# Quantised feed-forward: input rows scaled and rounded by GpSimd, last block of the inner width padded to 128 columns

## The edit

GpSimd scales and rounds the inputs of pairs 2 to 7; VectorE keeps the block maxima and their reciprocals (`f_xstat`), and all of pairs 0 and 1. `fh`'s last block is filled up with zeros to 128 columns, and so are the rows of the down weights, so that all six blocks have one shape. Two semaphores of loads are merged into one.

```diff
-        fs = sb("fs", [P, 2, 2 * D // BLK], F32, ffn)
+        fs = sb("fs", [P, 2, 2, 2 * D // BLK], F32, ffn)
-        fh = sb("fh", [P, 2, INTER], F32, ffn)
+        fh = sb("fh", [P, 2, len(FI) * P], F32, ffn)
...
+            def f_xstat(p):
+                wait(dve, fs_["xnorm"], p + 1)
+                wait(dve, fs_["xq"], p - 1)
+                s = fs[:, p % 2]
+                ch.link(dve.tensor_reduce(s[:, 0], fx[:, :].rearrange("p (g k) -> p g k", k=BLK), AX.X, ALU.max, apply_absolute_value=True))
+                ch.link(dve.tensor_scalar(s[:, 0], s[:, 0], 1.0 / 6.0, 1e-12, ALU.mult, ALU.max))
+                dve.reciprocal(s[:, 1], s[:, 0]).then_inc(fs_["xstat"], 1)
...
                 if t % 2 == 0 and t + 4 < TILES:
-                    f_xscale(t // 2 + 2)
-                if t % 2 and t + 3 < TILES:
-                    f_xround(t // 2 + 2)
+                    f_xstat(t // 2 + 2)
                 f_hround(t, t % 2)
...
+            pool.memset(fh[:, :, INTER:], 0.0).then_inc(fw["zero"], 1)
+            def f_xquant(p):
+                s = fs[:, p % 2]
+                blocks = lambda a: a.rearrange("p (g k) -> p g k", k=BLK)
+                pool.wait_ge(fs_["xstat"], p - DVE_PAIRS + 1)
+                wait(pool, fs_["xq"], p)
+                ch.link(pool.tensor_scalar(s[:, 1], s[:, 1], TIES_DOWN, None, ALU.mult))
+                ins = pool.tensor_tensor(blocks(fa[:, :]), blocks(fx[:, :]), bcast(s[:, 1], 2, BLK), ALU.mult)
+                ins.then_inc(fs_["xscaled"], 1)
+                wait(pool, fs_["xmag"], p + 1)
+                ch.link(pool.tensor_scalar(fm[:, :], fm[:, :], MAGIC, None, ALU.max))
+                ch.link(pool.tensor_tensor(fa[:, :], fa[:, :], fm[:, :], ALU.add))
+                ch.link(pool.tensor_tensor(fa[:, :], fa[:, :], fm[:, :], ALU.subtract))
+                wait(pool, fs_["xt"], 2 * (p - 1))
+                pool.tensor_tensor(blocks(fn[:, p % 2]), blocks(fa[:, :]), bcast(s[:, 0], 2, BLK), ALU.mult).then_inc(fs_["xq"], 1)
+            for p in range(DVE_PAIRS, PAIRS):
+                f_xquant(p)
...
-                        act.activation(dst[:, par, 4], ps[:, bank, 0:P], ACT.Copy)
-                        r = FI[5][1]
-                        ins = act.activation(dst[0:r, par, 5], ps[0:r, bank, P:2 * P], ACT.Copy)
+                        ins = act.activation(dst[:, par, 4:6].rearrange("p j n -> p (j n)"), ps[:, bank, 0:2 * P], ACT.Copy)
...
-                        c, r = FI[j]
-                        ins = open_transpose(ps[0:r, 4 + g, (j - 4 * g) * P:(j - 4 * g + 1) * P], fh[:, par, c:c + r], j == 4 * g)
+                        at = slice((j - 4 * g) * P, (j - 4 * g + 1) * P)
+                        ins = open_transpose(ps[:, 4 + g, at], fh[:, par, j * P:(j + 1) * P], j == 4 * g)
...
-                    less(ps[:, 5, 0:P], fhT_hi[:, par, 4])
-                    r = FI[5][1]
-                    ins = less(ps[0:r, 5, P:2 * P], fhT_hi[0:r, par, 5])
+                ins = less(ps[:, 4 + g, 0:len(tiles) * P], fhT_hi[:, par, tiles[0]:tiles[-1] + 1].rearrange("p j n -> p (j n)"))
...
-                    ins = three(ps[:, 6, 0:D], fhT_hi[0:r, par, j], fhT_lo[0:r, par, j], wd_hi[0:r, j], wd_lo[0:r, j],
+                    ins = three(ps[:, 6, 0:D], fhT_hi[:, par, j], fhT_lo[:, par, j], wd_hi[:, j], wd_lo[:, j],
```

More of the change, by code:

```diff
@@ L71 @@
 TIES_DOWN = 1.0 - 2.0 ** -22
+DVE_PAIRS = 2
 CREDIT = 4
@@ L315, in build @@
         ld = {n: sem(f"ld_{n}") for n in
-              "const x0 x1 ctx k v q w1 w2 bias gu up d wg rank eb".split()}
+              "const x0 x1 ctx k v q w1 w2 bias gu up d gate eb".split()}
         stored = sem("stored")
@@ L342, in build @@
         fw = sems("fw", "zero ratio mag quant wt hi less lo")
-        fs_ = sems("f", "xnorm xmag hmag xscaled xq xt xhi xl xlo gate gu silu prod scaled hq ht hthi hl htlo down res")
+        fs_ = sems("f", "xnorm xmag hmag xstat xscaled xq xt xhi xl xlo gate gu silu prod scaled hq ht hthi hl htlo down res")
         rt = sems("r", "const xn xt full logit logits_out gates prob both rank spread picked rows meta")
@@ L443, in _ @@
             barrier(sp, 6)
-            sp.dma_start(wg_e[:, :, :], I["L1_ffn_gate"].rearrange("(k p) e -> p k e", p=P)).then_inc(ld["wg"], 16)
-            sp.dma_start(rank[:, :], I["c_rank"]).then_inc(ld["rank"], 16)
+            sp.dma_start(wg_e[:, :, :], I["L1_ffn_gate"].rearrange("(k p) e -> p k e", p=P)).then_inc(ld["gate"], 16)
+            sp.dma_start(rank[:, :], I["c_rank"]).then_inc(ld["gate"], 16)
             sp.dma_start(eb1[:, :, :], I["L1_ffn_b1_cols"].rearrange("p (e f) -> p e f", f=FH)).then_inc(ld["eb"], 16)
@@ L756, in f_xscale @@
                 wait(dve, fs_["xq"], p)
-                f_ratio(fx[:, :], fa[:, :], fs[:, :, :]).then_inc(fs_["xscaled"], 1)
+                f_ratio(fx[:, :], fa[:, :], fs[:, p % 2]).then_inc(fs_["xscaled"], 1)
+            def f_xstat(p):
[5 more added lines that the diff above has]
+                dve.reciprocal(s[:, 1], s[:, 0]).then_inc(fs_["xstat"], 1)
             def f_xround(p):
@@ L761, in f_xround @@
                 wait(dve, fs_["xt"], 2 * (p - 1))
-                f_round(fn[:, p % 2], fa[:, :], fm[:, :], fs[:, :, :]).then_inc(fs_["xq"], 1)
+                f_round(fn[:, p % 2], fa[:, :], fm[:, :], fs[:, p % 2]).then_inc(fs_["xq"], 1)
             def f_prod(t, par):
@@ L769, in f_prod @@
                 two = lambda a: a.rearrange("p (b n) -> p b n", b=2)
-                dve.tensor_tensor(two(fh[:, par]), two(fth[:, par]), ps[:, 2:4, 0:IH], ALU.mult).then_inc(fs_["prod"], 1)
+                dve.tensor_tensor(two(fh[:, par, 0:INTER]), two(fth[:, par]), ps[:, 2:4, 0:IH], ALU.mult).then_inc(fs_["prod"], 1)
             def f_scale(t, par):
@@ L774, in f_scale @@
                 wait(dve, fs_["hq"], t)
-                f_ratio(fh[:, par], fha[:, :], fhs[:, :, :]).then_inc(fs_["scaled"], 1)
+                f_ratio(fh[:, par, 0:INTER], fha[:, :], fhs[:, :, :]).then_inc(fs_["scaled"], 1)
             def f_hround(t, par):
                 wait(dve, fs_["hmag"], t + 1)
-                f_round(fh[:, par], fha[:, :], fhm[:, :], fhs[:, :, :]).then_inc(fs_["hq"], 1)
+                f_round(fh[:, par, 0:INTER], fha[:, :], fhm[:, :], fhs[:, :, :]).then_inc(fs_["hq"], 1)
             def f_residual(t):
@@ L797, in f_step @@
                     moments(t - 1)
-            for p in range(2):
+            for p in range(DVE_PAIRS):
                 f_xscale(p)
@@ L829, in _ @@
             dve.wait_ge(rt["logit"], TILES)
-            dve.wait_ge(ld["rank"], 16)
+            dve.wait_ge(ld["gate"], 32)
             E3 = lambda a: a[:, :, :]
@@ L1057, in _ @@
             pool.tensor_scalar(shift1[:, :], shift1[:, :], -1.0, None, ALU.mult).then_inc(rs[1], 1)
-            barrier(pool, 4)
+            pool.wait_ge(rs[1], 2)
+            for w in (wd_hi, wd_lo):
+                ins = pool.memset(two_parts(w[INTER % P:, len(FI) - 1]), 0.0)
+            ins.then_inc(fw["zero"], 1)
+            pool.wait_ge(fw["zero"], 2)
+            barrier(pool, 4)
+            pool.memset(fh[:, :, INTER:], 0.0).then_inc(fw["zero"], 1)
[15 more added lines that the diff above has]
+                f_xquant(p)
             inverse_deviation(2, 1, last=EARLY)
@@ L1695, in f_hlow @@
                 wait(pe, fs_["hthi"], 2 * t + g + 1)
-                if g == 0:
-                    ins = less(ps[:, 4], fhT_hi[:, par, 0:4].rearrange("p j n -> p (j n)"))
-                else:
-                    less(ps[:, 5, 0:P], fhT_hi[:, par, 4])
-                    r = FI[5][1]
-                    ins = less(ps[0:r, 5, P:2 * P], fhT_hi[0:r, par, 5])
+                tiles = range(4 * g, min(4 * g + 4, len(FI)))
+                ins = less(ps[:, 4 + g, 0:len(tiles) * P], fhT_hi[:, par, tiles[0]:tiles[-1] + 1].rearrange("p j n -> p (j n)"))
                 ins.then_inc(fs_["hl"], 1)
@@ L1706, in f_down @@
                 wait(pe, fs_["res"], t)
-                for j, (_, r) in enumerate(FI):
+                for j in range(len(FI)):
                     if j == 4:
                         wait(pe, fs_["htlo"], 2 * t + 2)
-                    ins = three(ps[:, 6, 0:D], fhT_hi[0:r, par, j], fhT_lo[0:r, par, j], wd_hi[0:r, j], wd_lo[0:r, j],
+                    ins = three(ps[:, 6, 0:D], fhT_hi[:, par, j], fhT_lo[:, par, j], wd_hi[:, j], wd_lo[:, j],
                                 j == 0, j == len(FI) - 1)
@@ L1734, in f_step @@
                     f_down(t - 1, now)
+            pe.wait_ge(fw["zero"], 3)
             for t in range(2):
@@ L1772, in _ @@
                 if t == 1:
-                    pe.wait_ge(ld["wg"], 16)
+                    pe.wait_ge(ld["gate"], 32)
                 r_transpose(t)
```

## The computation

```python
def fp4_quant_dequant(x):                       # blocks of 16 along the last dim
    scale = max(max(abs(xb)) / 6.0, 1e-12)
    xn = xb / scale
    q = GRID[searchsorted(MID, abs(xn))] * sign(xn) * scale   # 0 .5 1 1.5 2 3 4 6
def fp4_linear(x, w): return einsum('bsk,nk->bsn', quant(x), quant(w))

def ffn(x, w_gate, w_up, w_down):               # 256 -> 704 -> 256
    h = silu(fp4_linear(x, w_gate)) * fp4_linear(x, w_up)
    return fp4_linear(h, w_down)
x = x + tanh(g_ffn[0]) * ffn(layernorm(x), ...)
```

## Where the time went without the edit

| | |
|---|---|
| median of three runs | 722.7 us |
| span of the profiled execution | 722.9 us |
| TensorE busy | 588.9 us (81%) |
| VectorE busy | 529.4 us (73%) |
| ScalarE busy | 344.7 us (48%) |
| GpSimd busy | 272.9 us (38%) |
| first and last product of the inner row (`fh`, L770) | 245.5 and 376.8 us |
| granted TensorE clock, 250 to 380 us | 1.00 |

### Its profile

One profiled execution on the slowest core, in us unless ns is written; L12 is line 12 of the kernel. 1 busy time (PEld: TensorE's weight loads), 2 busy tenths in 40 slices (PEclk: granted clock), 3 DMA queues, 4 the chain that ended last, 5 costly groups with the idle time before them and its releaser, 6 DMA issues.

```text
span 722.9 us, 15609 instructions
## 1 busy us (share of the span) xinstructions
PE 588.9 (81%) x5546; PEld 522.2 (72%) x5546; DVE 529.4 (73%) x1114; ACT 344.7 (48%) x869; POOL 272.9 (38%) x282
## 2 busy tenths in 40 slices
PE   5569999899527899999975899998824999999950
PEld 4268999699513778888864799997622899999940
DVE  6668888578995699999883688987588455445537
ACT  3646676432125444454432567765320655555520
POOL 2757777700200000000010368887323455555420
PEclk9569999999855899999997799999955999999995
DMA  8010000030000000000000400000480222222229
GB/s 236 25 44 2 2 3 2 8 115 0 1 0 0 1 1 1 1 1 1 0 1 22 155 2 3 2 3 1 149 319 22 64 77 78 78 74 82 67 80 306
DMA packets 27731, 36.69 MB, mean 51 GB/s; under 512 B 4156, under 2 KB 22397, under 8 KB 27530
## 3 DMA queue, kind: packets, MB, share of 16 engines
q1 hardware_dynamic: 23914, 25.48, 11.0%
q0 software_dynamic: 3744, 10.23, 4.6%
HBM read 26.39 MB, written 9.31 MB: 49 GB/s over the span
## 4 chain that ended last, share of the span: by engine, by line
PE 35%; DVE 22%; issue 4%; DMA 2%; ACT 2%; POOL 1%; SPq 1%; POOLq 0%; DVEq 0%; ACTq 0%
PE ps L1422 9%; PE ps L1423 8%; PE ps L1424 8%; PE ps L1537 3%; PE ps L1826 2%; PE ps L1522 2%; DVE fhs L712 2%; DVE fh L770 2%; DVE x_sb L949 2%; DVE fha L721 1%; DVE fh L722 1%; DVE fha L720 1%; PE ps L1803 1%; DVE fhs L714 1%; DMA el_w<-in_L_ffn_W_dram 1%
## 5 line engine op out<-in xcount | busy, mean ns | idle before, releaser
L979 POOL TENSOR_TENSOR rstd<-mv,eps_col 128x4 f32<-128x4 f32 (+3 forms) x9 | 1.8, 203 | 258.9 <-DVE mv L489 258.9
L1016 POOL TENSOR_TENSOR p_lo<-prob,p_hi 128x616 f16<-128x616 f32 x64 | 87.2, 1363 | 4.0
L478 DVE CAST ehT_hi<-ehid 128x512 fp32r<-128x512 f32 x39 | 16.7, 427 | 61.9 <-ACT ehid L1399 61.9
L1010 POOL CAST p_hi<-prob 128x616 f16<-128x616 f32 x64 | 44.6, 697 | 44.6 <-ACT prob L1171 44.5
L1080 POOL DMA_INDIRECT y_rows<-rn,dst_row x39 | 38.7, 991 | 55.9 <-DVE rn L930 55.9
L1171 ACT ACTIVATE prob<-prob 128x616 f32<-128x616 f32 x64 | 45.9, 718 | 27.5 <-DVE prob L602 27.5
L1179 ACT ACTIVATE pT<-ps 128x512 f32<-128x512 f32 (+1 forms) x96 | 46.7, 521 | 24.0 <-PE ps L1522 23.9
L602 DVE TENSOR_TENSOR prob<-ps,smax 128x308 f32<-128x308 f32 x128 | 55.3, 473 | 2.2
L1076 POOL DMA_INDIRECT rn<-x_rows,src_row x39 | 39.6, 1016 | 36.9 <-DVE dst_row L895 25.3
L597 DVE TENSOR_REDUCE smax<-ps 128x8 f32<-128x616 f32 x64 | 50.5, 789 | 0.7 <-PE ps L1424 0.7
L1385 ACT ACTIVATE eh<-ps 128x512 f32<-128x512 f32 x39 | 23.3, 597 | 55.2 <-PE ps L1424 55.2
(11 more groups left out here) (299 smaller groups left out, 2001.3 us busy)
## 6 DMA issues: line engine op xcount, KB each, us to landing
el_w<-in_L_ffn_W_dram SPq DMA_DIRECT2D x16, 512.0 KB, 7.8
eh_w<-y_rows SPq DMA_DIRECT2D x16, 256.0 KB, 6.0
x_sb<-in_x_dram SPq DMA_DIRECT2D x4, 512.0 KB, 7.8
x_rows<-rn SPq DMA_DIRECT2D x4, 512.0 KB, 9.9
out_dram<-x_sb SPq DMA_DIRECT2D x16, 128.0 KB, 4.0
stage<-in_L_xattn_W_dram SPq DMA_DIRECT2D x2, 512.0 KB, 3.9
eb<-in_L_ffn_b_dram SPq DMA_DIRECT2D x1, 1024.0 KB, 9.2
w<-in_L_ffn_w_down_dram SPq DMA_DIRECT2D x1, 704.0 KB, 6.1
```

Of the source, the lines that this page charges most:

```text
L1010: pool.tensor_copy(p_hi[:, t % 2, c], prob[:, t % 2, c]).then_inc(s["hi"], 1)
L1016: pool.tensor_tensor(p_lo[:, t % 2, c], prob[:, t % 2, c], p_hi[:, t % 2, c], ALU.subtract).then_inc(s["lo"], 1)
```

## Measured

Change in run time: +0.66%.

| | before | changed |
|---|---|---|
| median | 723.06 us (722.56 to 724.39, 4 runs) | 728.99 us (727.92 to 729.93, 4 runs) |
| ratio | | 1.0066, 95% interval 1.0039 to 1.0093 |
| span of the profiled execution | 722.9 us | 727.8 us |
| device time of that execution | not on record | 729.93 us |
| GpSimd busy | 272.9 us | 323.2 us |

The change costs 5.9 us: slower, clear of noise, inside the forecast range and 3 us above the forecast of 726. A later comparison of the same two kernels, with ten runs of the changed one, gave 1.0042 (1.0021 to 1.0064).

The account below looks back on a forecast made before the run. VectorE was taken to bound tiles with input work only just, above a loop of 8.51 us, with GpSimd's passes locking against VectorE's. 722.7 + 4.3 (six slower pairs) - 1 (last tiles) = 726 us, range 717 to 731.

Parts of the forecast that it names:

- The bound: Loop over tiles: VectorE bounds tiles with input work only just; behind it a loop of 8.51 us; undisturbed pair 16.6 us.
- The lock: GpSimd passes and two-input SBUF VectorE operations exclude each other for whole instructions; a pair takes 17.9 to 18.8 us.
- the last tiles: The four last tiles of the stage, forecast to give back about 1 us.
- the sign: Whole kernel: forecast slower, chance 0.57, against 0.23 faster and 0.20 within 0.3%.
- The even tile: Even step: VectorE's scaling falls between GpSimd's rounding passes, which follow one another without slack; 9.2 to 9.5 us.
- The odd tile: Odd step: GpSimd's last pass delays VectorE's scaling by 0.4 to 1.0 us; tile of 8.7 to 9.3 us.
- "lighter" pass: One of GpSimd's new passes over input rows, put at about 0.6 us beside four of about 1.25 us.
- The padding: Zero-filled last block shortens down product and evictions inside the loop by some 0.2 us a tile, an estimate.
- the sum of 726: Whole kernel: 722.7 us plus 4.3 for six pairs, less 1 for the four last tiles, gives 726 us.

## Review

### Why the prediction was right, and what it missed

The main cause of the measured outcome: GpSimd's new passes and VectorE's passes with two inputs in SBUF didn't run at the same time: one stood still until the other had ended, and what that delayed let TensorE's clock fall. With GpSimd's five large passes cut to 16 columns, and every wait and instruction kept, the kernel took 714.4 us instead of the 727.9 to 729.0 of the changed one, and VectorE's delayed passes went from 1.57 and 1.63 us back to 0.89. So the passes as they are turned a gain of 9.6 us over the kernel before (724.0 beside it) into a loss of 3 to 6. It happened in two parts. The standing still by itself used up the gain: with the clock held up by spare matmuls on TensorE, the changed kernel was level with the kernel before (725.0 us against 724.9). The falls of the clock made it a loss: without the spare matmuls it took 727.9 us beside it.

- *The bound.* The prediction said that VectorE bounds the tiles only just, and that behind it stands a loop of 8.51 us (product, scaling, ScalarE's absolute value and evictions, down product, residual), so that an undisturbed pair of tiles would take 16.6 us. The size was right: with small GpSimd passes a pair took 16.66 (twice 8.33), against 17.64 before.
- *The lock.* It was read from a cast on GpSimd and a VectorE operation of the kernel before that had been stretched from 1.89 to 3.17 us and from 2.29 to 3.86, and applied to this stage: 17.9 to 18.8 us a pair. The mechanism was right. Measured: 17.84 (8.72 and 9.12) where the clock held, just under that range and 0.2 above the 17.64 of before. That is 1.2 us over six pairs, less than the last tiles give back, so the sign, which the prediction drew from this step, came from the clock as well. The Trainium skill ("SBUF — State Buffer", "Who interferes with whom") says that a VectorE instruction with two inputs in SBUF contends with a GpSimd instruction that reads SBUF, for ports under an exclusive lock. The trace agrees: a GpSimd pass over just 16 columns, issued 0.19 us into a VectorE pass of 0.89, lasted 0.77 us and ended when that one had, where other passes of its size took 0.22.
- *The even tile* was mis-sized: 9.2 to 9.5 us forecast, 8.72 measured. Two things were priced too high. GpSimd's pass with the scale broadcast over blocks of 16 needs about 0.9 us once it gets in, not 1.25; and only one of VectorE's three rounding passes had to wait (0.74 us), of which the loop's slack took 0.35.
- *The odd tile* was right in size: 0.4 to 1.0 us of delay forecast, 9.12 less 8.33 measured, 0.79. It is the scaling pass (0.68) and a small operation on the block maxima ahead of it (0.31 us instead of 0.19). The pass that held up the scaling was GpSimd's last but one, not the last as forecast: its "lighter" pass, put at 0.6 us with no row behind that figure, took 1.49 and moved the chain back.
- *What was missing is TensorE's clock.* The late scaling leaves TensorE idle for 1.5 to 2.2 us in the odd tiles, and in two or three of six its clock falls from 2.4 to 1.2 GHz in the down product that follows: 0.8 to 1.3 us each in the first profile, 1.1 in the second. The prediction had no term for it. Five spare matmuls in that idle stretch kept the clock at its full level in all of them, and the kernel took 725.0 us instead of 727.9 beside it. Without the padding the down product keeps TensorE busy for longer, the wait was 1.05 us and in the one profile the clock fell only in the first odd tile; but three of the ten executions of that kernel took 733 us, at a lower mean clock and without a trace.
- *The first odd tile* was not singled out: it took 11.1 us, and 10.0 with the idle stretch filled, against 8.9 before. Tile 0 has no residual to add, so GpSimd's chain stands 0.85 us later against VectorE's than in the other odd tiles (its addition starts 1.65 us after the product, 0.80 elsewhere), and the small operation on the block maxima took 1.15 us instead of 0.19, ahead of a scaling pass that took 1.56.
- *The padding* was put (an estimate) at 0.2 us a tile inside the loop and 1 us for the last tiles. It measured 0.2 (8.31 against 8.51) and, from tile 12 to the last residual, 1.6. Alone, with VectorE's work as before, it made the kernel 722.5 us against 724.0, an interval that just touches no change. Beside GpSimd's passes it gave nothing that can be measured: 727.0 us with it, 726.6 without, the loads apart in both.

So the sum of 726 came near partly by luck, with two errors against each other: six even tiles 0.5 to 0.8 us too dear (3 to 5 us), and no term for the clock (2 to 3 us) or for what the first odd tile loses even at full clock (1.1 us). The merged wait for two loads, which in the first profile stood beside a router that was 2.0 us later, is not a cause of the loss that these times can show: with the loads apart the ratio was 1.0038, merged 1.0066 and 1.0042. It idles TensorE 0.5 to 0.9 us longer, but in three other profiles with it the router was 0.1 to 0.4 us later than in the kernel before, and not 2.0. Why some odd tiles lose the clock and others with the same idle stretch don't is left open.

### What to carry to other kernels

Before moving elementwise work from VectorE to an idle GpSimd, list the VectorE operations around it that have two inputs in SBUF: here they and GpSimd's passes took turns, and what counts is whether a GpSimd pass can be under way when such an operation is next on the critical loop. It was here: taking four passes of 0.69 us off VectorE freed about 1 us of a pair of tiles (17.64 to 16.66), and two meetings of 0.7 us each cost it 1.2 again (17.84). Operations with one input belong on the list too, as the first point below shows. Measure what the move could bring by shrinking the moved passes to a few columns with all waits kept: if that is much faster (here 13 to 15 us), the move is worth another place in the loop, or another engine. A delay in one engine can cost twice, the second time through the clock of a TensorE that is made to wait.

### What the runs showed of the hardware

- A TENSOR_SCALAR in place over 128x44 f32 on VectorE, one input, was also held up by a GpSimd pass: 1.15 us instead of 0.19 when it was issued at 253.73 and GpSimd's pass ran from 253.55 to 254.83.
- GpSimd's TENSOR_TENSOR over 128x512 f32 took 1.28 us with two full inputs; with one input broadcast over blocks of 16, 1.58 to 1.62 including 0.7 of waiting. Its TENSOR_SCALAR with a maximum over 128x512 f32 took 1.49 us, longer than an addition of two such tiles. It took that in all six pairs, while the VectorE operations beside it were others in the first pair than in the rest and none had two inputs in SBUF, so this is hardly waiting.
- In the first profile of the changed kernel the clock fell 1.2 to 1.8 us after TensorE had resumed behind an idle stretch of 1.6 to 2.2 us, not in the stretch; the down product was then spaced at 0.21 us a matmul instead of 0.12. The length of the wait alone doesn't tell: in the first profile of the changed kernel the clock fell after 2.20, 1.60 and 1.59 us of it and not after 1.58, 1.55 and 1.48, and in the second after 1.55 and not after 1.60.
